# Four blocks in one pipelined kernel: normalisation on VectorE instead of POOL, and the terms of q and k sent in two halves

## The chip, the cores and the metric

One core of one Trainium2 chip. The metric is the time of one execution on the device in microseconds; the numbers given are medians of several runs, and the profile is of one further run.

## The reference

Eight sequences of 512 positions and 128 channels go through four residual blocks, each on the layer-normalised activations (mean and variance over the channels, eps 1e-5, no gain):

```python
x = x + attn_a(layernorm(x))   # 16 heads of 8, causal softmax(q k^T / sqrt(8)) v, then W_O
x = x + ffn(layernorm(x))
x = x + attn_b(layernorm(x))   # the same with rotary positions on q and k, scale 1/sqrt(128)
x = x + ffn(layernorm(x))

def ffn(x):                    # x_prev is x moved by one position
    xr, xk = mu_r*x + (1-mu_r)*x_prev, mu_k*x + (1-mu_k)*x_prev
    return sigmoid(xr @ W_r.T) * (square(relu(xk @ W_k.T)) @ W_v.T)
```

All inputs and the result are float32.

## The kernel before

A unit is one sequence in one layer (attention and the ffn behind it): 16 units, 0 to 7 without rotation and 8 to 15 with it (`turned`). Positions are cut into 4 tiles of 128, the 16 heads into 4 groups of 4. Everything is one software pipeline written out by hand: `body(u)` runs for u from -3 to 17 on every engine, has 4 slots (s) of 12 steps (i), and in each step each engine issues what its own list says for that slot and step. The engines share only semaphores, so the order inside one engine is fixed and an instruction that waits holds up all that stand behind it on that engine.

TensorE does per step a piece of the first pass of scores (`pass1`, group s of unit u), whose row maxima VectorE takes (`row_max`, with a custom reduction), and a piece of the second pass (`pass2`, two slots behind), whose exponentials ScalarE takes (`exps`). At four steps of a slot it multiplies masked exponentials with v (`times_v`). Both passes have rings of three banks: step i of pass 1 needs the maxima of step i-3, and of pass 2 the exponentials of step i-3. The list `ROUNDS` places the other products and transposes, all through one bank, `shared`: transposes of the first normalisation (`xn_t`, for unit u+2, slot 1), of the second (`fx_t`, for unit u-2, slot 1, step 9), the projections, the maxima (`max_t`, step 4 of each slot), and the ffn's products `fk` (slot 1, step 11), `fr` and `fv` (slot 2). Each round waits until the round before it has been taken out of `shared`.

For more than bf16 accuracy q and k are split into three bf16 parts (`parts`): ScalarE casts the leading part (`cast_part` k=0), POOL subtracts it (`rest` k=0, to `qk_rest`), ScalarE casts the second (`cast_part` k=1), POOL subtracts again for the third (`rest` k=1). SyncE's queue writes them out as 6 terms for q (side 0) and 6 for k (side 1) with three DMAs a side (`send_terms`, `TERM_RUNS`), and fetches them back head by head into `aug` (`fetch_terms`). The row maxima are also split into three parts on POOL (`split_max`), transposed (`max_t`), copied by ScalarE (`nmax_t`), and put into the rows behind the terms by four DMAs (`put_max`). SyncE's order in a body is: fetch group 1, maxima of group 3 of the unit before, fetch 2, maxima 0, fetch 3, `send_terms(u+1)`, maxima 1, fetch group 0 of u+1, maxima 2, `swap(u+2)`.

The normalisation: VectorE makes statistics (`stats`, L698) and mean and variance (`mean_var`, L706), POOL the reciprocal deviation with a power (`inv_std`, L867 and L869) and then the normalised tiles, four instructions of 128x128 (`normalise`, L878), which TensorE transposes. The first (`first_normalise`, from `x_sb`, for unit u+2) stands in slot 0, step 8 of POOL; the second (from `x_mid`, for unit u-2) in slot 1, step 6. `x_mid` is made by `add_attn` on VectorE (L739).

In units with rotation ScalarE copies q and k out (`qk`), SyncE swaps halves (`qk_sw`), VectorE multiplies by the cosines (`rotate_cos`, L751), and POOL multiplies the swapped half by the sines and adds (`rotate`, L895 and L899, in slot 0 step 10, behind a mask). ScalarE's first cast (slot 1, step 1) waits for that; behind the casts stand `exps` and the copy of xn_t (L548). POOL also masks the exponentials on the diagonal (`mask`, L858, 16 a unit).

Of the kernel before, what the change touches and what calls it, by code (L numbers as in the profile page):

```python
# [11 lines left out]
P = 128  # L12
# [42 lines left out]
    [(3, "vproj", 0, 0), (4, "max_t", -1, 3), (6, "attn_t", -2, 0), (10, "oproj", -2, 0)],  # L55
    [(3, "xn_t", 2, 0), (4, "max_t", 0, 0), (9, "fx_t", -2, 0), (11, "fk", -2, 0)],
    [(3, "fr", -2, 0), (4, "max_t", 0, 1), (8, "fv", -2, 0), (11, "qproj", 2, 0)],
    [(2, "onat", -1, 0), (4, "max_t", 0, 2), (7, "onat", -1, 1), (10, "kproj", 2, 0)],
# [40 lines left out]
def build(nc, x_d, w_d, wf_d, mu_d, rope_d, out_d):  # L99
    with ExitStack() as ctx:  # L100
# [138 lines left out]
        def _(sp):  # L239
# [24 lines left out]
            def send_terms(v):  # L264

                if not active(v):
                    return
                sp.wait_ge(part0, due(sp, (v + 1) * 2))
                sp.wait_ge(part1, due(sp, (v + 1) * 2))
                sp.wait_ge(part2, due(sp, (v + 1) * 2))  # L270
                for g in range(GROUPS):
                    sp.wait_ge(aug_in[g], due(sp, (v - 1) * 32))
                for side, t0, n, part, step in TERM_RUNS:
                    src = parts[:, part, side, :].unsqueeze(1).broadcast_to([P, n, SEQ]) if step == 0 \
                        else parts[:, part:part + n, side, :]
                    sp.dma_start(terms_d[v % 2, side, t0:t0 + n].rearrange("t p n -> p t n"), src).then_inc(terms_out, 16)
# [240 lines left out]
        def _(act):  # L517
# [93 lines left out]
            def body(u):  # L611
                for s in range(SLOTS):
                    for i in range(STEPS):
# [10 lines left out]
                        if s == 1:  # L624
                            if i == 1:
                                cast_part(u + 1, 0, 0)
                                cast_part(u + 1, 0, 1)
                            if i == 2:
                                take(u + 2, "xn_t", 0)
                            if i == 4:  # L630
                                take(u, "max_t", 0)
# [5 lines left out]
                        if s == 2:  # L637
                            if i == 0:
                                take(u - 2, "fk", 0)
                            if i == 2:  # L640
                                take(u - 2, "fr", 0)
# [16 lines left out]
        def _(dve):  # L658
# [59 lines left out]
            def divide(v, k):  # L718
# [3 lines left out]
                if k == 0:  # L722
# [9 lines left out]
                    .then_inc(taken["onat"], 1)  # L732

            def add_attn(v):
                if not active(v):
# [26 lines left out]
            def body(u):  # L762
                if u == 0:
                    mix_weights()
                for s in range(SLOTS):
                    for i in range(STEPS):
                        row_max(u, s, i)
                        if s == 0:
                            if i == 4:
                                mean_var(u + 2, 0)  # L770
                            if i == 7:
                                rotate_cos(u + 1, 1)
                        if s == 1:
                            if i == 1:
                                add_attn(u - 2)
                            if i == 2:
                                stats(u - 2, 1, x_mid, 0)
                                stats(u - 2, 1, x_mid, 1)
                                stats(u - 2, 1, x_mid, 2)
                                stats(u - 2, 1, x_mid, 3)  # L780
                            if i == 3:
                                mean_var(u - 2, 1)
                        if s == 2:
                            if i == 8:
                                use_gate(u - 2)
                        if s == 3:
                            if i == 2:
                                divide(u - 1, 0)
                            if i == 5:
                                rotate_cos(u + 2, 0)  # L790
                            if i == 7:
# [23 lines left out]
        def _(pool):  # L815
# [54 lines left out]

            def normalise(v, which, x, t):

                if not active(v):
                    return
                if t == 0:
                    pool.wait_ge(ln_rstd[which], due(pool, v + 1))
                    pool.wait_ge(made["xn_t" if which == 0 else "fx_t"], due(pool, v))
                pool.tensor_scalar(xn[which][:, t * P:(t + 1) * P], x[:, t * P:(t + 1) * P], mv[which][:, t, 0:1],  # L878
                                   rstd[which][:, t:t + 1], ALU.subtract, ALU.mult).then_inc(ln_done[which], 1)

            def first_normalise(v, t):

                if active(v):
                    normalise(v, 0, x_at(v), t)

            def rotate(v, step):
# [40 lines left out]
            def body(u):  # L927
                for s in range(SLOTS):
                    for i in range(STEPS):
                        if s == 0:  # L930
# [6 lines left out]
                            if i == 7:  # L937
                                mask(u - 1, 2, 0)
                                inv_std(u + 2, 0)
                            if i == 8:  # L940
                                first_normalise(u + 2, 0)
                                first_normalise(u + 2, 1)
                                first_normalise(u + 2, 2)
                                first_normalise(u + 2, 3)
                            if i == 10:
# [3 lines left out]
                        if s == 1:  # L949
# [4 lines left out]
                            if i == 6:  # L954
                                mask(u - 1, 2, 3)
                                inv_std(u - 2, 1)
                                normalise(u - 2, 1, x_mid, 0)
                                normalise(u - 2, 1, x_mid, 1)
                                normalise(u - 2, 1, x_mid, 2)
                                normalise(u - 2, 1, x_mid, 3)  # L960
                                rest(u + 1, 0, 0)
# [82 lines left out]
```

## Time and profile before

| | |
|---|---|
| median of 3 runs | 781.04 us (780.31 to 785.73) |
| the profiled execution | 781.0 us, of which 779.3 us are the span |
| mean granted TensorE clock | 0.919 of full speed |
| instructions | 16852 |

The span runs from the first instruction to the last; what lies around it (1.7 us) is start and end. The profile gives busy time by engine, waits by who released whom, a chain of waits followed back from the last instruction, and the clock that was granted to TensorE in any stretch (1.00 is 2.4 GHz, 0.50 is 1.2 GHz).

### The profile page before, as it was taken

What the parts mean: (1) busy time and instruction counts of PE and PEld (TensorE: products, weight loads), DVE (VectorE), ACT (ScalarE), POOL (GpSimd) and SP (SyncE); (2) the same over time, 40 slices, a digit from 0 to 9 for tenths busy, and PEclk for the clock granted to TensorE, in tenths of its full rate; (3) what the DMA queues carried; (4) which work ended last, traced back from release to release, by engine and by line L of the source; (5) the groups of instructions that cost most, each with busy time, mean ns of one, the idle gap of its engine ahead of it and who ended that gap; (6) DMA issues with size and microseconds to landing.
All of it is one profiled execution on the core that took longest, in us unless ns stands there. A gap on an engine that the chain in (4) does not pass through costs nothing.

```text
span 779.3 us, 16852 instructions
## 1 busy us (share of the span) xinstructions
PE 665.1 (85%) x5440; PEld 300.7 (39%) x5440; DVE 530.1 (68%) x2427; ACT 498.3 (64%) x1073; POOL 499.1 (64%) x829
## 2 busy tenths in 40 slices
PE   2489898989898998979797997979799798989855
PEld 0123343434343444434343443434344343434333
DVE  3187785968678695959587694867769486777220
ACT  1247876877777786767576675767677586666710
POOL 7254757485857667685948768495786848554522
PEclk9999998999899999999798897979999797999975
DMA  6422313113131313223132322303232221310200
GB/s 199 141 77 70 124 43 112 55 51 116 41 106 44 123 44 124 70 94 80 43 103 70 124 70 94 77 25 124 69 124 71 94 76 46 104 42 24 83 13 13
DMA packets 52375, 62.36 MB, mean 80 GB/s; under 512 B 5056, under 2 KB 38720, under 8 KB 52160
## 3 DMA queue, kind: packets, MB, share of 16 engines
q1 hardware_dynamic: 52288, 61.30, 26.9%
q8 instruction: 43, 0.70, 0.4%
q14 instruction: 44, 0.36, 0.2%
HBM read 29.03 MB, written 27.26 MB: 72 GB/s over the span
## 4 chain that ended last, share of the span: by engine, by line
PE 52%; DVE 16%; POOL 15%; issue 6%; SPq 4%; ACT 4%; DMA 4%; POOLq 0%; ACTq 0%; DVEq 0%
PE pv L378 12%; PE p L346 10%; DVE spill L683 9%; POOL xn L878 7%; PE shared L450 7%; PE p L362 5%; PE shared L406 4%; PE shared L458 4%; SPq L298 3%; DMA aug<-nmax_t 3%; POOL rstd L869 2%; PE shared L411 2%; PE shared L443 2%; PE shared L465 2%; DVE bn L698 2%
## 5 line engine op out<-in xcount | busy, mean ns | idle before, releaser
L683 DVE CUSTOM_DVE_ANT_0 spill<-p,causal 128x128 bf16<-128x128 f32 (+3 forms) x1024 | 443.0, 485 | 183.2 <-PE p L346 180.7
L531 ACT ACTIVATE probs<-p 128x512 f32<-128x512 f32 (+2 forms) x768 | 364.3, 525 | 81.1 <-PE p L362 76.2
L346 PE MATMUL p<-aug 48*128 48x128 bf16 (+3 forms) x1024 | 242.3, 323 | 16.5 <-DMA aug<-terms 8.7
L362 PE MATMUL p<-aug 51*128 51x512 bf16 (+3 forms) x1024 | 235.4, 319 | 7.3 <-DMA aug<-nmax_t 6.3
L858 POOL TENSOR_SCALAR_AFFINE_SELECT probs<-probs 128x512 f32<-128x512 f32 x256 | 161.2, 637 | 97.4 <-ACT probs L531 97.3
L378 PE MATMUL pv<-probs,v_aug 128*32 128x512 f32 (+3 forms) x2048 | 198.0, 460 | 0.0
L346 PEld LDWEIGHTS p<-aug 48*128 48x128 bf16 x1024 | 71.6, 97 | 206.6 <-DVE rmax L683 123.4
L683 DVE DVE_READ_ACCUMULATOR2_ANT rmax<- 128x1 f32 x1024 | 84.5, 83 | 0.0
L362 PEld LDWEIGHTS p<-aug 51*128 51x128 bf16 x1024 | 72.8, 97 | 25.7 <-DMA aug<-nmax_t 10.8
L378 PEld LDWEIGHTS pv<-probs,v_aug 128*32 128x32 f32 x2048 | 41.2, 110 | 56.7 <-issue 48.1
L450 PE MATMUL shared<-fx,w_mix 128*128 128x512 f32 x64 | 52.3, 965 | 3.9 <-ACT fx L584 3.0
L918 POOL TENSOR_TENSOR x_sb<-gated,x_mid 128x512 f32<-128x512 f32 x16 | 20.6, 1286 | 50.1 <-DVE gated L759 50.1
L878 POOL TENSOR_SCALAR xn<-x_sb,mv,rstd 128x128 f32<-128x128 f32 x64 | 50.6, 803 | 1.7
L878 POOL TENSOR_SCALAR xn<-x_mid,mv,rstd 128x128 f32<-128x128 f32 x64 | 50.0, 794 | 1.7
L417 PE MATMUL shared<-ident_b,nmax_p 128*12 128x128 bf16 x256 | 25.4, 223 | 27.2 <-ACT xn_t L548 24.9
L406 PE MATMUL shared<-xn_t,w_all 128*128 128x512 f32 x64 | 40.7, 721 | 5.6 <-ACT xn_t L548 3.0
L584 ACT COPY fx<-shared 128x512 f32<-128x512 f32 x16 | 9.4, 588 | 50.8 <-PE shared L443 50.8
L575 ACT COPY nmax_t<-shared 12x512 bf16<-12x512 bf16 x64 | 36.3, 568 | 8.6 <-PE shared L417 8.5
L443 PE MATMUL shared<-ident,xn 128*128 128x128 f32 x64 | 15.1, 379 | 28.4 <-POOL xn L878 28.4
L908 POOL TENSOR_TENSOR qk_rest<-qk_rot,parts 128x512 f32<-128x512 f32 x32 | 37.0, 1158 | 3.4 <-ACT parts L606 3.4
L417 PEld LDWEIGHTS shared<-ident_b,nmax_p 128*12 128x12 bf16 x256 | 15.8, 88 | 60.1 <-POOL nmax_p L849 32.4
L867 POOL TENSOR_TENSOR ve<-mv,eps_t 128x4 f32<-128x4 f32 x32 | 6.4, 199 | 49.9 <-DVE mv L706 49.9
(65 smaller groups left out, 694.5 us busy)
## 6 DMA issues: line engine op xcount, KB each, us to landing
aug<-terms SPq DMA_DIRECT2D x128, 192.0 KB, 3.5
terms<-parts SPq DMA_DIRECT2D x32, 384.0 KB, 3.1
terms<-parts SPq DMA_DIRECT2D x32, 256.0 KB, 3.2
terms<-parts SPq DMA_DIRECT2D x32, 128.0 KB, 3.1
aug<-nmax_t SPq DMA_DIRECT2D x256, 3.0 KB
qk_sw<-qk SPq DMA_DIRECT2D x16, 256.0 KB, 3.7
x_sb<-in_x SPq DMA_DIRECT2D x8, 256.0 KB, 5.8
out<-x_sb SPq DMA_DIRECT2D x8, 256.0 KB, 3.0
```

The source lines that it names most:

```text
L346: last = pe.matmul(out[:, n_, :], aug[row:row + TERM_ROWS, 0, pair, qt * P:(qt + 1) * P], aug[row:row + TERM_ROWS, 1, pair, 0:length], sta ...
L362: last = pe.matmul(p2[:, i % RING, m * width:(m + 1) * width], aug[row:row + AUG_ROWS, 1, pair, kt * P:(kt + 1) * P], aug[row:row + AUG_RO ...
L378: last = pe.matmul(pv[OW * j:OW * (j + 1), kt * P:SEQ], v_operand(v, kt, g, j), probs[g % 2][:, j, P_OFF[kt]:P_OFF[kt] + SEQ - kt * P], st ...
L406: last = pe.matmul(shared[:, :], weight(v, w), xn_t[v % 2][:, :], start=True, stop=True)
L417: last = pe.transpose(shared_b[0:4 * PARTS, tile_t(t)], nmax_p[:, t, :, :, :].rearrange("p a b k -> p (a b k)"), ident_b[:, :])
L450: last = pe.matmul(shared[:, :], w_mix[:, 1, old, :], fx[:, 1 - old:1 - old + SEQ], start=(old == 0), stop=(old == 1))
L531: act.activation(dst, src, ACT.Exp).then_inc(exp_done, 1)
L575: act.copy(nmax_t[:, :], shared_b[0:4 * PARTS, 0:SEQ]).then_inc(taken[name], 1)
L683: last = dve.tensor_tensor_reduce(out=spill[:, g % 2, GH * P * (qt * (qt + 1) // 2) + j * length:GH * P * (qt * (qt + 1) // 2) + (j + 1) * ...
L858: pool.affine_select(out=blk, in_=blk, compare_op=ALU.is_ge, fill=0.0, base=0, pattern=[[0, GH], [1, P]], channel_multiplier=-1).then_inc( ...
L878: pool.tensor_scalar(xn[which][:, t * P:(t + 1) * P], x[:, t * P:(t + 1) * P], mv[which][:, t, 0:1], rstd[which][:, t:t + 1], ALU.subtract ...
L908: pool.tensor_tensor(qk_rest[:, half], qk_rot[:, half], parts[:, 0, side, :], ALU.subtract).then_inc(rest0, 1)
```

## The change

- `normalise` and `first_normalise` go from POOL to VectorE: the same four 128x128 instructions, with the same waits, in the same slots and steps (0, 8 and 1, 6). `inv_std` stays on POOL.
- `send_terms` waits for each side's parts by itself: q's three DMAs go out when q's three parts are there, and then k's.
- VectorE: `add_attn`, `stats` and `mean_var` of the second normalisation one step earlier in slot 1; `rotate_cos(u + 2, 0)` from step 5 to step 1 of slot 3.
- TensorE: `xn_t` from step 3 to 2 of slot 1, `fr` from step 3 to 1 of slot 2. ScalarE: the cast of k's leading part from step 1 to 2 of slot 1, behind the copy of xn_t; the taking of `fr` from step 2 to 1 of slot 2.

```diff
-    [(3, "xn_t", 2, 0), (4, "max_t", 0, 0), (9, "fx_t", -2, 0), (11, "fk", -2, 0)],
-    [(3, "fr", -2, 0), (4, "max_t", 0, 1), (8, "fv", -2, 0), (11, "qproj", 2, 0)],
+    [(2, "xn_t", 2, 0), (4, "max_t", 0, 0), (9, "fx_t", -2, 0), (11, "fk", -2, 0)],
+    [(1, "fr", -2, 0), (4, "max_t", 0, 1), (8, "fv", -2, 0), (11, "qproj", 2, 0)],
...
-                sp.wait_ge(part0, due(sp, (v + 1) * 2))
-                sp.wait_ge(part1, due(sp, (v + 1) * 2))
-                sp.wait_ge(part2, due(sp, (v + 1) * 2))
                 for g in range(GROUPS):
                     sp.wait_ge(aug_in[g], due(sp, (v - 1) * 32))
-                for side, t0, n, part, step in TERM_RUNS:
+                for at, (side, t0, n, part, step) in enumerate(TERM_RUNS):
+                    if at % PARTS == 0:
+                        sp.wait_ge(part0, v * 2 + side + 1)
+                        sp.wait_ge(part1, v * 2 + side + 1)
+                        sp.wait_ge(part2, v * 2 + side + 1)
...
                             if i == 1:
                                 cast_part(u + 1, 0, 0)
-                                cast_part(u + 1, 0, 1)
                             if i == 2:
                                 take(u + 2, "xn_t", 0)
+                                cast_part(u + 1, 0, 1)
...
+            def normalise(v, which, x, t):
+
+                if not active(v):
+                    return
+                if t == 0:
+                    dve.wait_ge(ln_rstd[which], v + 1)
+                    dve.wait_ge(made["fx_t" if which else "xn_t"], v)
+                dve.tensor_scalar(xn[which][:, t * P:(t + 1) * P], x[:, t * P:(t + 1) * P], mv[which][:, t, 0:1],
+                                  rstd[which][:, t:t + 1], ALU.subtract, ALU.mult).then_inc(ln_done[which], 1)
...
+                            if i == 8:
+                                first_normalise(u + 2, 0)
+                                first_normalise(u + 2, 1)
+                                first_normalise(u + 2, 2)
+                                first_normalise(u + 2, 3)
                         if s == 1:
-                            if i == 1:
+                            if i == 0:
                                 add_attn(u - 2)
-                            if i == 2:
+                            if i == 1:
                                 stats(u - 2, 1, x_mid, 0)
...
-                            if i == 3:
+                            if i == 2:
                                 mean_var(u - 2, 1)
+                            if i == 6:
+                                normalise(u - 2, 1, x_mid, 0)
+                                normalise(u - 2, 1, x_mid, 1)
+                                normalise(u - 2, 1, x_mid, 2)
+                                normalise(u - 2, 1, x_mid, 3)
...
                         if s == 3:
+                            if i == 1:
+                                rotate_cos(u + 2, 0)
                             if i == 2:
                                 divide(u - 1, 0)
-                            if i == 5:
-                                rotate_cos(u + 2, 0)
```

The rest of the diff takes `normalise` and its eight calls out of POOL's list and moves ScalarE's taking of `fr`.

## Rows read from the trace of the kernel before

**Rows 1.** The page, busy time of each engine over the span (part 1).
```profile
PE 665.1 (85%) x5440; PEld 300.7 (39%) x5440; DVE 530.1 (68%) x2427; ACT 498.3 (64%) x1073; POOL 499.1 (64%) x829
```
**Rows 2.** The list of waits: who waited for whom, us in total, times, longest.
```profile
PEld shared L443 <- POOL xn L878: 34.1, 16, 7.2
...
ACT parts L606 <- POOL qk_rot L899: 29.6, 8, 3.9
...
PE shared L417 <- ACT xn_t L548: 24.9, 8, 3.5
```
**Rows 3.** The chain in order of time: start, us, what.
```profile
121.43 1.04 POOL rstd L869
...
290.34 1.04 POOL rstd L869
...
653.00 1.04 POOL rstd L869
```
**Rows 4.** Timeline of POOL, 409 to 460 us: start, us, instruction [idle before].
```profile
415.27 3.21 POOL L878 TENSOR_SCALAR xn<-x_sb,mv,rstd 128x128 f32<-128x128 f32 x4
...
419.05 2.37 POOL L895 TENSOR_TENSOR qk_rest<-qk_sw,rope 128x1024 f32<-128x1024 f32 x1
421.56 2.36 POOL L899 TENSOR_TENSOR qk_rot<-qk_rot,qk_rest 128x1024 f32<-128x1024 f32 x1
...
425.32 0.23 POOL L849 TENSOR_TENSOR nmax_p<-nmax_r,nmax_p 128x16 bf16<-128x16 f32 x1
...
427.52 3.13 POOL L878 TENSOR_SCALAR xn<-x_mid,mv,rstd 128x128 f32<-128x128 f32 x4
```
**Rows 5.** Timeline of ScalarE, the same stretch.
```profile
415.98 1.75 ACT L531 ACTIVATE probs<-p 128x384 f32<-128x384 f32 x4
...
424.00 1.14 ACT L606 CAST parts<-qk_rot 128x512 bf16<-128x512 f32 x2 [3.92 <-POOL qk_rot L899]
```
**Rows 6.** Timeline of TensorE, the same stretch: max_t, fx_t and fk.
```profile
426.26 0.59 PE L417 MATMUL shared<-ident_b,nmax_p 128*12 128x128 bf16 x4 [3.50 <-ACT xn_t L548]
...
430.70 1.11 PE L443 MATMUL shared<-ident,xn 128*128 128x128 f32 x4 [0.22 <-POOL xn L878]
...
432.66 3.02 PE L450 MATMUL shared<-fx,w_mix 128*128 128x512 f32 x4
```
**Rows 7.** Timeline of TensorE in a later body: fx_t and fk.
```profile
568.47 0.66 PE L443 MATMUL shared<-ident,xn 128*128 128x128 f32 x4 [0.55 <-POOL xn L878]
...
569.97 1.96 PE L450 MATMUL shared<-fx,w_mix 128*128 128x512 f32 x4 [0.41 <-ACT fx L584]
```
**Rows 8.** Stretches of 3 us: busy time by engine, then granted clock, DMA share, GB/s.
```profile
424.00:427.00 3.00, 0.74 (x6) 0.47 (x8) 0.00 (x0) 3.00 (x7) 2.69 (x8) 0.59 0.00 0
...
430.00:433.00 3.00, 2.69 (x19) 1.50 (x16) 1.48 (x5) 1.22 (x4) 3.00 (x4) 0.50 0.01 2
```
**Rows 9.** Timeline of VectorE and TensorE in a body without rotation, 238 to 254 us.
```profile
247.66 0.37 DVE L706 BATCH_NORM_AGGREGATE mv<-bn 128x2 f32<-128x6 f32 x4
...
249.36 0.55 DVE L683 CUSTOM_DVE_ANT_0 spill<-p,causal 128x384 bf16<-128x384 f32 x1
...
252.78 0.66 PE L443 MATMUL shared<-ident,xn 128*128 128x128 f32 x4 [2.53 <-POOL xn L878]
```
**Rows 10.** Single lines (min, median, max ns, starts), then groups by line (busy us, mean ns).
```profile
L807 DVE TENSOR_SCALAR w_mix<-w_ffn,mu x2: 283/286/288, 19.3 to 19.7; 128x128 f32<-128x128 f32 x2
L807 DVE TENSOR_SCALAR w_mix<-w_ffn,not_mu x2: 281/282/283, 19.5 to 19.9; 128x128 f32<-128x128 f32 x2
...
L878 POOL TENSOR_SCALAR xn<-x_mid,mv,rstd 128x128 f32<-128x128 f32 x64 | 50.0, 794 | 1.7
...
L450 PE MATMUL shared<-fx,w_mix 128*128 128x512 f32 x64 | 52.3, 965 | 3.9 <-ACT fx L584 3.0
...
L588 ACT ACTIVATE k_relu<-shared 128x512 f32<-128x512 f32 x16 | 9.5, 593 | 6.8 <-PE shared L450 6.8
```
**Rows 11.** Timeline of SyncE's queue at the start: the first six term transfers.
```profile
26.30 3.85 SPq L276 DMA_DIRECT2D terms<-parts  x6
```
**Rows 12.** The cosine product on VectorE: all sixteen, then one from the timeline, 409 to 460 us.
```profile
L751 DVE TENSOR_TENSOR qk_rot<-qk,rope x16: 686/687/852, 314.2 to 644.5; 128x512 f32<-128x512 f32 x16
...
416.19 0.85 DVE L751 TENSOR_TENSOR qk_rot<-qk,rope 128x512 f32<-128x512 f32 x1
```

More of the change, by code:

```diff
@@ L732, in divide, with first_normalise @@
                     .then_inc(taken["onat"], 1)
+            def normalise(v, which, x, t):
[6 more added lines that the diff above has]
+                                  rstd[which][:, t:t + 1], ALU.subtract, ALU.mult).then_inc(ln_done[which], 1)
+            def first_normalise(v, t):
+                if active(v):
+                    normalise(v, 0, x_at(v), t)
             def add_attn(v):
@@ L772, in body @@
                                 rotate_cos(u + 1, 1)
+                            if i == 8:
[3 more added lines that the diff above has]
+                                first_normalise(u + 2, 3)
                         if s == 1:
+                            if i == 0:
+                                add_attn(u - 2)
                             if i == 1:
-                                add_attn(u - 2)
-                            if i == 2:
                                 stats(u - 2, 1, x_mid, 0)
@@ L869, in inv_std @@
                 pool.tensor_tensor(rstd[which][:, :], ve[which][:, :], mhalf[:, :], ALU.pow).then_inc(ln_rstd[which], 1)
[L871 to L884, printed above, removed]
             def rotate(v, step):
@@ L939, in body @@
                                 inv_std(u + 2, 0)
[L940 to L944, printed above, removed]
                             if i == 10:
@@ L956, in body @@
                                 inv_std(u - 2, 1)
[L957 to L960, printed above, removed]
                                 rest(u + 1, 0, 0)
```

## Prediction

> **What bounds the kernel now.** I read the page's busy shares first: TensorE is busy 85% of the span and every other engine between 64% and 68% [rows 1], so the question is only when TensorE stands still and why. The list of waits answers it. Apart from short waits for VectorE's maxima, what TensorE waits for longest at a time is POOL's normalisation (34.1 us before the weight loads of fx_t, once in each of 16 bodies) and, in the 8 bodies that rotate q and k, ScalarE's copy of xn_t (24.9 us), while ScalarE itself waits 29.6 us for POOL's rotation [rows 2]. The reader should see that both lead to POOL, in slots 0 and 1 of the body.
>
> The chain in order of time gives the period: the reciprocal deviations of the second normalisation start at 121.43, 290.34 and 653.00, so four bodies without rotation take 42.2 us each and the eight with it 45.3 us [rows 3]. Then I followed one body with rotation, 409 to 436 us. POOL normalises x of unit u+2 for 3.2 us, then masks, rotates for 2.37 and 2.36 us until 423.9, splits the maxima until 425.55 and only at 427.52 starts the second normalisation, 3.13 us [rows 4]. ScalarE is free from 420.1 but its next instruction, the cast of q's leading term, waits 3.92 us for the rotation [rows 5]. The copy of xn_t stands behind it, so TensorE sits idle 3.50 us before max_t; fx_t starts at 430.70, and the two-tap product fk after it takes 3.02 us [rows 6]. In another body the same fk took 1.96 us [rows 7]; the difference is the granted clock, 0.50 (the 1.2 GHz level) in 430 to 433, after 424 to 427 in which TensorE had worked 0.74 of 3 us [rows 8]. So each stop is paid twice.
>
> In a body without rotation TensorE waits 2.53 us before fx_t for the same normalisation, with VectorE just ahead of it: mean and variance end at 248.03, and the seventh maximum's work ends where the eighth starts, 249.36 [rows 9].
>
> **The normalisation itself.** POOL loses 8 instructions of 794 ns a body, 6.3 us [rows 10]. VectorE gains 8 of a form the trace does not show (two per-partition scalars, f32, 128x128). The nearest row is the mixing of the weights, one such scalar and one operation: up to 288 ns each, and the four of them started at 19.3, 19.5, 19.7 and 19.9 [rows 10]. So four cost 0.8 us if they overlap like these and 1.15 us if they do not; I take 0.9, since these are queued back to back too. VectorE's load rises by 1.8 us a body, from about 33 (530 us over 16 bodies), which is no bound in a period of 39 or 40 us. VectorE is strictly in order, so what stands behind the new instructions is the rest of the row maxima, and through them TensorE's first pass.
>
> First normalisation (slot 0, step 8): POOL began it at 415.27, so the scalars were there by then; VectorE reaches step 8 after its cosine product (416.19) and one maximum, at about 417.6. It does not wait, and costs its 0.9 us in a stretch where VectorE has almost no idle time.
>
> Bodies with rotation, step by step. With 3.2 us off POOL, its mask must wait for the exponential of step 7, which ends at about 416.4 [rows 5]; 0.6 us of mask (what lies between the first two of [rows 4]) and the two rotations then end near 421.9 instead of 423.9. ScalarE casts q then, and xn_t no longer waits for the cast of k (0.57 us of the 1.14 [rows 5]), so max_t, which ScalarE released at 426.26, could go 2.6 us earlier, at 423.7. POOL's own path to max_t, 1.63 us from the end of the rotation to the end of the split, gives 423.5. So 0.9 of the 3.5 us stays. POOL needs 1.97 us more to reach the second normalisation's scalars [rows 4]: 425.5. VectorE, late by its first normalisation, ends the maxima of step 6 at about 425.7, so it hardly waits; four instructions take it to 426.6, and fx_t starts at 426.7, 4.0 us earlier. With the clock kept, fx_t to the end of fk takes 3.46 us as in [rows 7], so fk ends at 430.2 and not at 435.7: 5.5 us. Some of the eight already lose less to the clock, so I take 5.3 each, **42.4 us**.
>
> Bodies without rotation: the steps of add_attn, statistics and mean one earlier take one pair of maxima out from ahead of the mean, which pays for the 0.9 us that slot 0 put there; the scalars stay at about 249.5. The seventh maximum ends 0.75 us later, at 250.1, and the four instructions at 251.0: fx_t starts 1.7 us earlier. fk at 1.96 instead of a mean of 3.27 (52.3 us over 16 bodies [rows 10]) gives 1.3 more: 3.0 us in 7 bodies (five early, two late), **21 us**. What is late next is VectorE, not POOL.
>
> Head and tail: the first normalisation and the last stand alone on the path and each shrink from 3.13 to 0.9: **4.4 us**.
>
> **Terms sent apart.** The six issues took 3.85 us [rows 11]. Now the three for q go when q's third part is there, one POOL instruction before k's, so three issues (1.9 us) and what queues behind them on SyncE (put_max, the next fetch) come earlier; k's three wait where all six waited before, with the same instructions queued behind them. In steady bodies all of this is hidden: the fetch lands several us before its first product. For the first unit it is on the path, less about 0.7 us because the cast of k now stands behind the copy of xn_t; with a little in the second unit, **2 us**.
>
> **Steps moved.** The cast of k's leading term goes behind one exponential and the copy of xn_t, about 1.1 us; POOL's subtraction of q's part (1.2 us) and a mask cover it. xn_t one step earlier on TensorE: its bank is released by add_attn, also one earlier; nothing. The cosine product from step 5 to step 1 of slot 3 waits for ScalarE's copy of q, which is issued a step before: between a gain of 0.3 and a loss of 0.3; taken as 0. fr two steps earlier comes onto the heels of fk's ReLU, which must release the bank: 0 to 0.59 us (one ReLU [rows 10]); I take 0.3 in 15 bodies, **4 us lost**. The gate then also goes ahead of one exponential; it is within that.
>
> **What stays of the clock's cost.** About 1 us of idle remains around max_t and fx_t in a body, and some bodies will still fall to 1.2 GHz: I take a quarter of 15 at 1.5 us, **6 us lost**.
>
> Sum: 42.4 + 21 + 4.4 + 2 - 4 - 6 = 59.8. The profiled run took 781.0 us (span 779.3 and 1.7 around it), the median of three 781.04, so no correction: **721 us**. If the losses to clock and fr are absent it is 711; the ends of the other bounds (0.8 to 1.15 us for four instructions, fr, the cosine product: 0.5 us a body either way) make its own range 704 to 733.
>
> **The rivals.** (a) The clock falls in every body as before, since about 1 us of idle is enough. Then only the moved waits count: about 1.4 us is lost again in each of 15 bodies, of which 6 us are already in the sum: 736. For: in 424 to 427 the clock was already falling at the first work after the stop; against: the remaining idle is a quarter to a third of the old.
>
> (b) VectorE and POOL get in each other's way. The only VectorE operation with both operands in SBUF, the cosine product, took 852 ns while POOL normalised and 687 ns otherwise [rows 12]: 0.17 us, and it did not wait for the POOL instruction that was under way. At that price the rival is empty. If instead VectorE stands until a running POOL instruction ends, the first normalisation loses up to 1.8 us against the rotation (2.37 us [rows 4]) and the second about half of POOL's subtraction of parts, some 0.6: 8 x 1.8 + 15 x 0.6 = 23, giving 744. The Trainium skill, "SBUF — State Buffer", section "Who interferes with whom", states just such a rule: a one-source f32 instruction of this kind on VectorE may take the port pair that it shares with GpSimd, and the later of the two blocks for the whole instruction. By that rule 744; the trace's one collision does not show such a block, though for another form.
>
> (c) Slower: the same place, but each of the four instructions waits anew because POOL's next one gets in between. Slot 0 then pays two rotations and a mask, about 5 us, slot 1 about 3. That turns 5.3 saved into 2.7 lost in eight bodies, and 3.0 saved into about 1 lost in seven: 721 + 64 + 28 = 813. It decides from 4 us of such waiting a body. Only the 0.17 us above bears on it, against.
>
> (d) The rotation is held by something else (the swapped q and k, or the exponential), so the stop before max_t stays. Then bodies with rotation save about 2.2 us: 746. The cast's 3.92 us wait named POOL in all eight, against it.
>
> **How the numbers follow.** Chances: forecast 0.60, (a) 0.14, (b) 0.10, (d) 0.05, (c) 0.08, no change that shows 0.03. The range takes the forecast's spread and (a), (b), (d): 703 to 747. A measurement of this kernel can tell about 1% from no change. Faster by over 1%: 0.89, within 1%: 0.03, slower: 0.08.
>
> **What would show it.** After: ScalarE's wait before the cast of q about 1.8 us, not 3.9; TensorE's waits for normalisation below 10 us in all; VectorE's instructions near 0.2 us apart; granted clock mean above 0.96; period near 40 with rotation and 39 without. Wrong if VectorE's new instructions last over 0.6 us each, if row maxima wait for POOL's scalars, or if the granted clock still falls in every body.

## The result, and the profile after

The changed kernel takes 788.9 us (median of 8 runs, 786.88 to 790.34) where the kernel before, timed beside it, takes 781.84 (780.14 to 785.81): a ratio of 1.0081, 95% interval 1.0055 to 1.0106. 721 had been forecast. The profiled execution has a span of 785.2 us, and the granted clock is 0.920, as before (0.919).

The page's busy shares of the changed kernel, to be read against [rows 1]:

```profile
PE 661.6 (84%) x5440; PEld 298.9 (38%) x5440; DVE 612.3 (78%) x2555; ACT 499.4 (64%) x1073; POOL 406.6 (52%) x701
```

POOL lost 92.5 us of busy time with its 128 normalising instructions. VectorE gained 82 us, not the 29 of the forecast (16 x 1.8). The groups by line (busy us, mean ns of one) say where they are (89.8 together; neighbours overlap a little, which the busy time counts once, and the rest of VectorE lost some):

```profile
L742 DVE TENSOR_SCALAR xn<-x_sb,mv,rstd 128x128 f32<-128x128 f32 x64 | 51.0, 856 | 3.0 <-POOL rstd L895 3.0
L742 DVE TENSOR_SCALAR xn<-x_mid,mv,rstd 128x128 f32<-128x128 f32 x64 | 38.8, 666 | 3.0 <-POOL rstd L895 3.0
```

An instruction that was to last 0.29 us lasts 0.67 and 0.86 in the mean. That is no steady slowness. One body with rotation, the timeline of VectorE and POOL from 421 to 431 us (start, us, instruction, idle before it):

```profile
423.85 5.49 DVE L742 TENSOR_SCALAR xn<-x_sb,mv,rstd 128x128 f32<-128x128 f32 x4
429.26 0.68 DVE L684 CUSTOM_DVE_ANT_0 spill<-p,causal 128x512 bf16<-128x512 f32 x1
...
422.99 0.82 POOL L884 TENSOR_SCALAR_AFFINE_SELECT probs<-probs 128x512 f32<-128x512 f32 x1 [1.39 <-ACT probs L532]
423.79 2.35 POOL L906 TENSOR_TENSOR qk_rest<-qk_sw,rope 128x1024 f32<-128x1024 f32 x1
426.28 2.39 POOL L910 TENSOR_TENSOR qk_rot<-qk_rot,qk_rest 128x1024 f32<-128x1024 f32 x1
428.63 0.63 POOL L884 TENSOR_SCALAR_AFFINE_SELECT probs<-probs 128x512 f32<-128x512 f32 x1
```

The same four of VectorE one at a time (line 742, min/median/max of those in a stretch that holds just one, and its start):

```profile
L742 DVE TENSOR_SCALAR xn<-x_sb,mv,rstd x1: 2373/2373/2373, 423.8 to 423.8; 128x128 f32<-128x128 f32 x1
...
L742 DVE TENSOR_SCALAR xn<-x_sb,mv,rstd x1: 334/334/334, 426.1 to 426.1; 128x128 f32<-128x128 f32 x1
...
L742 DVE TENSOR_SCALAR xn<-x_sb,mv,rstd x1: 2358/2358/2358, 426.4 to 426.4; 128x128 f32<-128x128 f32 x1
...
L742 DVE TENSOR_SCALAR xn<-x_sb,mv,rstd x1: 661/661/661, 428.7 to 428.7; 128x128 f32<-128x128 f32 x1
```

Lay the two lists on top of each other. The first normalising instruction starts just behind POOL's first rotation instruction (423.79) and ends with it (426.1). The second slips in where POOL stands 0.14 us between its two, and lasts 0.33. The third stands until the second rotation instruction ends, and the fourth through the mask behind it. So 1.1 us of work takes 5.5, and the row maxima behind it start at 429.26. What this does to TensorE, in its timeline of the same stretch, and in a table of windows (busy time by engine, then granted clock, DMA share, GB/s):

```profile
430.09 0.37 PE L347 MATMUL p<-aug 48*128 48x128 bf16 x2 [5.42 <-DVE rmax L684]
...
439.83 0.66 PE L444 MATMUL shared<-ident,xn 128*128 128x128 f32 x4 [1.36 <-DVE xn L742]
```

```profile
424.00:427.00 3.00, 0.67 (x7) 0.27 (x5) 3.00 (x3) 1.04 (x3) 2.86 (x2) 1.00 0.30 94
428.00:434.00 6.00, 3.91 (x19) 1.12 (x20) 5.73 (x22) 1.90 (x4) 2.71 (x7) 0.50 0.02 4
```

The stop of 3.50 us before max_t [rows 6] is gone; a stop of 5.42 before the first pass has come up a few steps ahead of it, and the clock falls to 0.50 behind it as it did behind the old one [rows 8]. A body without rotation pays in slot 1, where POOL goes on to subtract q's part (L919) the moment the scalars are there (timeline of VectorE, POOL and TensorE from 247 to 256 us):

```profile
250.57 2.93 DVE L742 TENSOR_SCALAR xn<-x_mid,mv,rstd 128x128 f32<-128x128 f32 x4
...
249.96 1.16 POOL L919 TENSOR_TENSOR qk_rest<-qk_rot,parts 128x512 f32<-128x512 f32 x1
251.07 0.64 POOL L884 TENSOR_SCALAR_AFFINE_SELECT probs<-probs 128x512 f32<-128x512 f32 x1
251.68 1.15 POOL L919 TENSOR_TENSOR qk_rest<-qk_rot,parts 128x512 f32<-128x512 f32 x1
...
253.55 1.12 PE L444 MATMUL shared<-ident,xn 128*128 128x128 f32 x4 [2.10 <-DVE xn L742]
```

TensorE's stop before fx_t is 2.10 us there, after 2.53 [rows 9], with another engine's name on it. The list of waits (total, times, longest) shows the exchange for the whole program:

```profile
PE p L347 <- DVE rmax L684: 47.9, 23, 5.4
...
PEld shared L444 <- DVE xn L742: 30.0, 15, 5.1
...
ACT parts L607 <- POOL qk_rot L910: 2.3, 1, 2.3
...
PE shared L418 <- ACT xn_t L549: 0.3, 1, 0.3
```

Against [rows 2]: the copy of xn_t no longer holds TensorE (24.9 to 0.3), nor the rotation ScalarE (29.6 to 2.3), but the row maxima hold TensorE for 47.9 us, seven times 5.4 of which are stops like the one above (the eighth rotation has no first normalisation beside it), and the second normalisation for 30.0 where it was 34.1. The starts of fx_t give the periods, as the chain did in [rows 3]: first, fifth, thirteenth and last body, of the kernel before and then of the changed one (timelines of TensorE).

```profile
125.75 0.47 PE L443 MATMUL shared<-ident,xn 128*128 128x128 f32 x1 [2.53 <-POOL xn L878]
...
294.65 0.54 PE L443 MATMUL shared<-ident,xn 128*128 128x128 f32 x2 [2.53 <-POOL xn L878]
...
657.31 0.69 PE L443 MATMUL shared<-ident,xn 128*128 128x128 f32 x2 [1.43 <-POOL xn L878]
...
762.18 0.47 PE L443 MATMUL shared<-ident,xn 128*128 128x128 f32 x1 [6.86 <-POOL xn L878]
```

```profile
124.79 0.44 PE L444 MATMUL shared<-ident,xn 128*128 128x128 f32 x2 [2.10 <-DVE xn L742]
...
297.32 0.59 PE L444 MATMUL shared<-ident,xn 128*128 128x128 f32 x2 [2.10 <-DVE xn L742]
...
674.42 0.44 PE L444 MATMUL shared<-ident,xn 128*128 128x128 f32 x2 [1.40 <-DVE xn L742]
...
769.85 0.47 PE L444 MATMUL shared<-ident,xn 128*128 128x128 f32 x1 [4.76 <-DVE xn L742]
```

Four periods without rotation went from 42.2 to 43.1 us each, eight with it from 45.3 to 47.1, and the last three together from 104.9 to 95.4. So 3.6 + 14.4 us were lost, 9.4 won back in the last bodies, where POOL does not rotate any more, and 1.0 and 1.8 won before and after all that: but for rounding 5.9, the difference of the spans (785.2 and 779.3).

### The profile page after: what moved, and what is told of

Same layout as the page of the kernel before. It is cut to its first block, busy times and chain, and to the rows that moved or that the text cites. A ratio compares the mean times of both kernels' runs of the same rounds, so it can differ in the third digit from the quotient of the medians.

```text
span 785.2 us, 16868 instructions
## 1 busy us (share of the span) xinstructions
PE 661.6 (84%) x5440; PEld 298.9 (38%) x5440; DVE 612.3 (78%) x2555; ACT 499.4 (64%) x1073; POOL 406.6 (52%) x701
## 4 chain that ended last, share of the span: by engine, by line
PE 60%; DVE 23%; issue 5%; ACT 4%; DMA 3%; SPq 3%; POOL 2%; POOLq 0%; ACTq 0%; DVEq 0%
PE pv L379 16%; PE p L347 12%; DVE xn L742 11%; DVE spill L684 8%; PE p L363 6%; PE shared L451 6%; PE shared L407 4%; PE shared L459 4%; SPq L299 2%; PE shared L412 2%; PE shared L427 2%; DMA aug<-nmax_t 2%; PE shared L466 2%; PE shared L418 2%; PE shared L400 1%
## 5 line engine op out<-in xcount | busy, mean ns | idle before, releaser
L347 PE MATMUL p<-aug 48*128 48x128 bf16 (+3 forms) x1024 | 241.1, 319 | 61.6 <-DVE rmax L684 47.9
L884 POOL TENSOR_SCALAR_AFFINE_SELECT probs<-probs 128x512 f32<-128x512 f32 x256 | 163.8, 645 | 125.2 <-ACT probs L532 125.0
L379 PE MATMUL pv<-probs,v_aug 128*32 128x512 f32 (+3 forms) x2048 | 200.5, 465 | 0.0
L921 POOL TENSOR_TENSOR parts<-qk_rest,parts 128x512 bf16<-128x512 f32 x32 | 36.9, 1155 | 32.5 <-ACT parts L610 30.9
L742 DVE TENSOR_SCALAR xn<-x_sb,mv,rstd 128x128 f32<-128x128 f32 x64 | 51.0, 856 | 3.0 <-POOL rstd L895 3.0
L451 PE MATMUL shared<-fx,w_mix 128*128 128x512 f32 x64 | 48.3, 898 | 2.0 <-ACT fx L585 1.5
L858 POOL CAST nmax_p<-rmax 128x16 bf16<-128x16 f32 x64 | 13.6, 212 | 64.4 <-DVE rmax L684 64.4
L407 PE MATMUL shared<-xn_t,w_all 128*128 128x512 f32 x64 | 40.7, 721 | 4.5 <-ACT xn_t L549 3.0
L919 POOL TENSOR_TENSOR qk_rest<-qk_rot,parts 128x512 f32<-128x512 f32 x32 | 37.0, 1156 | 8.2 <-ACT parts L607 8.2
L742 DVE TENSOR_SCALAR xn<-x_mid,mv,rstd 128x128 f32<-128x128 f32 x64 | 38.8, 666 | 3.0 <-POOL rstd L895 3.0
L459 PEld LDWEIGHTS shared<-w_mix,fx 128*128 128x128 f32 x256 | 29.8, 191 | 17.4 <-ACT k_relu L589 17.4
```

What stands on the lines that cost most here:

```text
L347: last = pe.matmul(out[:, n_, :], aug[row:row + TERM_ROWS, 0, pair, qt * P:(qt + 1) * P], aug[row:row + TERM_ROWS, 1, pair, 0:length], sta ...
L379: last = pe.matmul(pv[OW * j:OW * (j + 1), kt * P:SEQ], v_operand(v, kt, g, j), probs[g % 2][:, j, P_OFF[kt]:P_OFF[kt] + SEQ - kt * P], st ...
L407: last = pe.matmul(shared[:, :], weight(v, w), xn_t[v % 2][:, :], start=True, stop=True)
L451: last = pe.matmul(shared[:, :], w_mix[:, 1, old, :], fx[:, 1 - old:1 - old + SEQ], start=(old == 0), stop=(old == 1))
L459: last = pe.matmul(shared[:, tile_t(t)], fx[:, at:at + P], w_mix[:, 0, old, :], start=(old == 0), stop=(old == 1))
L742: dve.tensor_scalar(xn[which][:, t * P:(t + 1) * P], x[:, t * P:(t + 1) * P], mv[which][:, t, 0:1], rstd[which][:, t:t + 1], ALU.subtract, ...
```

## The experiments

Theory P: a normalising instruction of VectorE stands until the POOL instruction under way ends, and each of the four does so anew. Rival L: VectorE simply has too much to do, so the maxima come late. Rival M: the moved steps cost the time. Each ratio is to the kernel before, timed beside the run, with its 95% interval.

**Normalisation back on POOL**, everything else as changed (`normalise` and its calls are POOL's again).

> The changed kernel with the normalisation put back on POOL and every other edit kept. Theory P (each of VectorE's normalising instructions stands until the POOL instruction under way has ended, about 4.3 us a body in slot 0 of bodies with rotation and 1.7 us in slot 1): the loss goes with the move, so the time is that of the kernel before less what the moved steps give, 774 to 783 us. Theory M (the moved steps and the terms sent apart cost, the normalisation does not): 788 us or more, since POOL's stops come back as well. Theory L (VectorE has too much to do in slots 0 and 1): 774 to 783 us, as P.

Measured: 779.57 us, ratio 0.9962 (0.9931 to 0.9994). The other edits, steps and terms together, are worth a few tenths of a per cent by themselves; rival M falls as the cause of the loss.

**Normalisation alone on VectorE**, everything else as before.

> The kernel before with the normalisation alone moved to VectorE, same slots and steps; no other edit. Theory P: the same waits of about 5.4 and 2.9 us for four instructions in the bodies with rotation, 785 to 800 us. Theory M: with the moved steps gone the gain that was forecast shows, 720 to 735 us. Theory L: 785 to 795 us.

Measured: 811.63, ratio 1.0381 (1.0333 to 1.0428). The longest instruction on x_sb is 2373 ns here too. The loss belongs to the move of the normalisation, and the other edits (steps and terms) take 22.7 us of it back in the changed kernel. The time lies above the range of every theory, P's by 11.6 us: TensorE's weight loads for fx_t wait 42.6 us for the second normalisation here, 30.0 in the changed kernel, and that had not been in the forecast.

**First normalisation earlier**: in slot 0 it goes from step 8 to step 6, ahead of the cosine product, so that it is through before POOL rotates. No instruction is removed.

```diff
-                            if i == 7:
-                                rotate_cos(u + 1, 1)
-                            if i == 8:
+                            if i == 6:
                                 first_normalise(u + 2, 0)
...
+                            if i == 7:
+                                rotate_cos(u + 1, 1)
```

> The changed kernel with VectorE's first normalisation two steps earlier, at step 6 of slot 0, where POOL has just ended the reciprocal deviations and waits for an exponential; the same work on every engine. Theory P: its four instructions take about 1.1 to 1.5 us in all bodies instead of 5.4 in those with rotation; the clock no longer falls there; 4 us in each of 8 bodies: 750 to 760 us. Theory L: VectorE's work and order in the slot are the same but for two maxima, so 785 to 790 us and the four instructions still take over 4 us. Theory M: 785 to 790 us.

Measured: 761.77, ratio 0.9740 (0.9696 to 0.9785), 1.8 us above the range that P gave. The instructions on x_sb (min/median/max) and those on x_mid, which were not touched:

```profile
L742 DVE TENSOR_SCALAR xn<-x_sb,mv,rstd x64: 334/342/732, 8.9 to 591.4; 128x128 f32<-128x128 f32 x64
...
L742 DVE TENSOR_SCALAR xn<-x_mid,mv,rstd x64: 333/671/1204, 122.9 to 744.2; 128x128 f32<-128x128 f32 x64
```

Only those that no longer meet the rotation became short. VectorE has the same list of instructions to do, so rival L falls.

**Both normalisations clear of POOL**: the kernel above, and POOL also waits in slot 1 until VectorE's second normalisation is through before it subtracts.

```diff
                                 inv_std(u - 2, 1)
+                                if active(u - 2):
+                                    pool.wait_ge(ln_done[1], (u - 1) * TILES)
                                 rest(u + 1, 0, 0)
```

> As the one before, and POOL also waits in slot 1 until VectorE has made the second normalisation, before it goes on to the subtractions. Theory P: the second normalisation's four instructions take 1.1 us instead of 2.6 to 2.9 in all 16 bodies, so 1.5 us in each and some of the clock's fall go as well: 722 to 740 us. Theory L: a wait more on POOL, nothing less on VectorE: no better than the one before.

Measured: 716.37 (714.49 to 718.20), ratio 0.9156 (0.9111 to 0.9202), clock 0.972; better than the range that P gave. The instructions, the waits for them, the stop before max_t, and the starts of fx_t in bodies 1, 5 and 13:

```profile
L742 DVE TENSOR_SCALAR xn<-x_sb,mv,rstd x64: 334/343/732, 8.9 to 552.5; 128x128 f32<-128x128 f32 x64
...
L742 DVE TENSOR_SCALAR xn<-x_mid,mv,rstd x64: 336/341/347, 122.4 to 696.9; 128x128 f32<-128x128 f32 x64
```

```profile
POOL qk_rest L919 <- DVE xn L742: 18.6, 13, 1.8
ACT parts L607 <- POOL qk_rot L910: 14.7, 8, 2.3
...
PEld shared L444 <- DVE xn L742: 8.7, 8, 5.1
```

```profile
123.54 0.44 PE L444 MATMUL shared<-ident,xn 128*128 128x128 f32 x2 [0.28 <-DVE xn L742]
...
278.15 0.44 PE L444 MATMUL shared<-ident,xn 128*128 128x128 f32 x2 [0.28 <-DVE xn L742]
...
436.61 0.38 PE L418 MATMUL shared<-ident_b,nmax_p 128*12 128x128 bf16 x4 [1.03 <-ACT xn_t L549]
...
603.60 0.44 PE L444 MATMUL shared<-ident,xn 128*128 128x128 f32 x2
```

A wait added to POOL, which stands 18.6 us for it in 13 bodies together, makes the program 45 us faster than the kernel above. The periods are 38.7 us without and 40.7 with rotation, close to the 39 and 40 forecast for the change.

**Waits only.** VectorE's list stays exactly that of the changed kernel; POOL waits before the rotation and before the subtraction.

```diff
+                                if active(u + 2):
+                                    pool.wait_ge(ln_done[0], (u + 3) * TILES)
                                 rotate(u + 1, 1)
```

> The changed kernel with VectorE's list untouched; only POOL gets two waits: it holds the rotation (slot 0) and the subtractions (slot 1) until VectorE has made the normalisation that stands there. Theory P: with POOL idle while VectorE normalises, each four take 1.1 us; the waits cost POOL about 1.1 us each, of which the one ahead of the rotation is on the path of bodies with rotation: 718 to 735 us. Theory L: VectorE does what it did in the changed kernel and POOL waits more: 788 us or more.

Measured: 735.90, ratio 0.9378 (0.9350 to 0.9407), 0.9 us above P's range. With nothing but waits on another engine the instructions on x_sb fall to 332/342/464 ns, and those on x_mid to 330/339/347, and 53 us go. This is the plainest evidence for P: no order on VectorE was changed and no work removed. It stays 20 us behind the both-clear kernel, most of it in the bodies with rotation (42.7 us instead of 40.7; its fx_t starts at 278.90 and 620.29 in bodies 5 and 13), where the rotation now waits for VectorE's step 8 (8.6 us over 7 bodies).

**Another form of instruction**: the normalisation as `scalar_tensor_tensor`, the reciprocal deviation as a second, broadcast tensor.

> The changed kernel with the same normalisation written with two tensor operands, both in SBUF (the deviations repeated along the tile as the second), in the same places. Theory P in its wide form (any VectorE instruction that reads two tensors from SBUF or writes in the fast form stands until POOL's instruction ends): four take 5.4 us against the rotation as before, 785 to 800 us. Theory P in its narrow form (only the one-tensor f32 form blocks; the cosine product with two tensors lost 0.17 us against POOL in the kernel before): four take 1.0 to 1.6 us everywhere, 718 to 735 us. Theory L: 785 to 795 us.

Measured: 793.23, ratio 1.0109 (1.0079 to 1.0139); on x_sb 336/438/2435 ns. A form with two tensor inputs is held as long, so P is not a matter of the two-scalar form alone.

**Clear, without the moved steps**: the kernel before with the normalisation on VectorE, at step 6, and POOL's wait.

> The kernel before with the normalisation on VectorE clear of POOL (first at step 6 of slot 0, POOL waiting in slot 1), and without the moved steps and the terms sent apart. If the moved steps matter little, as with the normalisation on POOL (2.6 us), 714 to 724 us. If they are what lets VectorE keep up, as the 22.7 us between the normalisation alone and the whole change suggest, 735 to 745 us.

Measured: 725.46, ratio 0.9233 (0.9198 to 0.9267). This lies between the two ranges, nearer the first. The steps moved and the terms sent apart are together worth 9 us once the collisions are gone (716.4 with them), more than the 2.6 with POOL normalising.

**Clear, `fr` back at step 3.**

> The version clear of POOL (716.4 us) with fr back at step 3 of slot 2 on TensorE and ScalarE. The prediction put fr's move at 0.3 us lost in each of 15 bodies: 710 to 714 us. If the move gains (the bank is free earlier for max_t, and VectorE has its gap in one piece): 718 to 724 us.

Measured: 715.90 (713.97 to 719.99), ratio 0.9134 (0.9096 to 0.9172): not told apart from `fr` at step 1.

**Rotation in pieces**: each of POOL's two rotation instructions of the changed kernel is cut into two halves.

```diff
-                    pool.tensor_tensor(qk_rot[:, :], qk_rot[:, :], qk_rest[:, :], ALU.add).then_inc(rope_done, 1)
+                    for h in range(2):
+                        hs = slice(h * SEQ, (h + 1) * SEQ)
+                        last = pool.tensor_tensor(qk_rot[:, hs], qk_rot[:, hs], qk_rest[:, hs], ALU.add)
+                    last.then_inc(rope_done, 1)
```

> The changed kernel, but each of POOL's two rotation instructions (1024 elements, 2.35 to 2.39 us) is cut into two of 512. Theory P (each normalising instruction of VectorE stands until the POOL instruction under way ends): no instruction on x_sb stands longer than about 1.3 us (2.4 us in the changed kernel), the four take about 3 us beside a rotation instead of 5.4, and the program gains up to 8 x 2.4 = 19 us: 768 to 782 us. Rival (VectorE stands until POOL's whole sequence, rotation and mask, is through, whatever its pieces): the four still take 5 us or more and the time stays at 786 to 794 us. Rival (the two only share bandwidth): each instruction is slowed in proportion, no instruction stands near 1.2 us, and the time stays too.

Measured: 777.64, ratio 0.9908 (0.9876 to 0.9940). POOL does a little more work for the same result, and the program is 11.3 us faster. VectorE's four in one body, and POOL's halves beside them (timelines):

```profile
421.89 3.98 DVE L742 TENSOR_SCALAR xn<-x_sb,mv,rstd 128x128 f32<-128x128 f32 x4
...
421.83 2.49 POOL L908 TENSOR_TENSOR qk_rest<-qk_sw,rope 128x512 f32<-128x512 f32 x2
424.46 2.54 POOL L915 TENSOR_TENSOR qk_rot<-qk_rot,qk_rest 128x512 f32<-128x512 f32 x2
```

The four last 1296, 1297, 335 and 1282 ns: three halves, and one slipped into the gap at 424.3. No instruction stands longer than 1302. So the length of the hold is that of one POOL instruction, not of POOL's sequence, and no sharing in proportion. I had put the four at 3 us; between two halves without a semaphore none slips through, so it is 4.0; the period with rotation falls from 47.1 to 45.7 us, and 8 x 1.4 = 11.2 is about the gain that was measured.

**Both engines normalise**: as in the both-clear kernel, but POOL does tiles 0 and 1 while VectorE does 2 and 3.

> The both-clear kernel (716.4 us), but POOL normalises tiles 0 and 1 and VectorE tiles 2 and 3, both from the same moment, so that VectorE's normalising instruction meets POOL's subtract-and-multiply instead of its rotation, rest or masks. If any POOL instruction keeps VectorE out (theory P in its wide form), VectorE's two take about 0.8 us each, ending with POOL's (0.8 us each); 724 to 736 us. If POOL's subtract-and-multiply is of a kind that leaves VectorE alone, as the cosine product of the kernel before suggested with its 852 ns beside it, VectorE's two stay at 0.33 to 0.40 us each, and the time is set by POOL's two of 0.8 us: 718 to 730 us. The duration of VectorE's two, not the time, tells them apart.

Measured: 729.62, ratio 0.9301 (0.9242 to 0.9360). Min/median/max:

```profile
L742 DVE TENSOR_SCALAR xn<-x_sb,mv,rstd x32: 345/370/396, 8.9 to 562.5; 128x128 f32<-128x128 f32 x32
L900 POOL TENSOR_SCALAR xn<-x_sb,mv,rstd x32: 786/864/1312, 9.0 to 563.2; 128x128 f32<-128x128 f32 x32
...
L742 DVE TENSOR_SCALAR xn<-x_mid,mv,rstd x32: 340/384/472, 121.1 to 708.7; 128x128 f32<-128x128 f32 x32
```

The time fits both ranges; the durations decide. In this trace the two engines' instructions do overlap: in one body POOL's runs from 112.17 to 113.04 us and VectorE's second from 112.37 to 112.76, so it ends while POOL's is still under way. Beside POOL's subtract-and-multiply VectorE's instruction loses 0.13 us at most, not the 0.5 that a hold of a whole POOL instruction of 0.8 us would cost. P is therefore not true of every POOL instruction: rotation, subtraction of parts and mask hold VectorE, the normalisation does not.

**Clear, terms sent together again.**

> The both-clear kernel (716.4 us) with the terms of q and k sent together again, as in the kernel before. If sending them apart is worth what the prediction gave it (2 us at most): 716 to 719 us. If the moved and parted transfers matter more once the clock is high: above 721 us. Theory P gives nothing for it.

Measured: 719.08 (718.25 to 726.21), ratio 0.9198 (0.9122 to 0.9274). The interval overlaps that of the both-clear kernel (0.9111 to 0.9202); 2.7 us between the medians agrees with the 2 of the forecast and can't be told from none.

## Why the prediction was wrong

**The step that failed** is "The normalisation itself" with what rivals (b) and (c) said of it. Four instructions were put at 0.9 us from a row of VectorE at 19 us, when POOL had nothing to do [rows 10]. Clear of POOL they do take 1.0 to 1.1. At their place they take 5.4 beside the rotation, up to 2.9 beside the subtractions and 1.5 beside a mask. The first of the signs of being wrong, over 0.6 us each, came true in the mean of both groups (0.86 and 0.67). Rival (c) had named this course: five microseconds in slot 0, three in slot 1. It got 0.08, because of one row, the cosine product's 0.85 us while POOL normalised [rows 12]. That row was right (the cosine product takes 685 to 691 ns everywhere in the changed kernel) and said nothing of the case: the POOL instruction in it was the subtract-and-multiply, beside which VectorE's normalising instruction loses 0.13 us at most by the run with both engines normalising. The change takes that very instruction off POOL and leaves VectorE to meet the rotation, the subtraction and the mask, for which there was no row. An unknown cost had been bounded by the nearest row, as it should be, but nearness was judged by VectorE's instruction and not by POOL's; the upper bound should have been POOL's longest instruction at that place, 2.37 us, four times over.

The Trainium skill, "SBUF — State Buffer", section "Who interferes with whom", says that an instruction of either engine may take a port pair that the two share, and that the later one then blocks entirely instead of sharing. The 2373 ns beside a POOL instruction of 2.35 us agree with it. It also says that a VectorE instruction with one SBUF input outside the fast modes does not contend, and the statistics (268 to 295 ns each, all 128 of the changed kernel, among them 4 beside the rotation's add and 28 beside a mask) agree. The only POOL instructions that it excepts are those that do not read SBUF, and only against a VectorE instruction with two inputs. The subtract-and-multiply reads it, and there the measurement decides: 340 to 472 ns beside it.

**Rival (c)'s price.** It gave 813; 788.9 was measured. A body with rotation was to lose 2.7 us and lost 1.8; one without was to lose about 1 and lost 0.9 in the four early ones. The largest difference is in the last three, which (c) counted as losing, but in which the change gained 9.4 in all.

**What was right.** With the collisions away, by a first normalisation two steps earlier and one wait on POOL, and all else as changed, 716.4 us stand against the 721 forecast, and the steps can be read off one by one. ScalarE's wait before the cast of q: 14.7 us over 8, 1.84 each, forecast 1.8. The stop left before max_t: 1.03, forecast 0.9. Periods 38.7 and 40.7, forecast 39 and 40. The granted clock 0.972, forecast above 0.96. TensorE's weight loads wait 8.7 us for the normalisation, forecast below 10. So what bounds the kernel, what the moved work frees and what it is worth were sized well. The closeness of the total is in part luck: the last three periods together fell from 104.9 to 93.7 us, more than was booked for them, and the steps moved, which give some of it, had been booked as no gain. None of it could show in the changed kernel, whose VectorE was late.

**Small terms.** The 4 us booked as lost to `fr` do not show (715.9 and 716.4, in runs that spread over 4 to 6 us). The steps moved earlier had been booked as covering VectorE's 0.9 us in slot 0; with the terms they are worth 9 us in the clear kernel and 22.7 in the colliding one, presumably because mean and variance, and fx_t with them, would otherwise stand still further back on a VectorE that is already late. The longer wait for the second normalisation without them (42.6 us after 30.0) fits, but which of the edits does it was not tried. The terms sent apart: not told from 2 us nor from 0. At the start the first six leave at 23.85 us (SyncE's queue in the changed kernel), 2.45 earlier than in [rows 11], but the first normalisation is faster there too:

```profile
23.85 3.85 SPq L277 DMA_DIRECT2D terms<-parts  x6
```

The upper end of the forecast's own range, 733, does not follow from the half microsecond a body that it names, which gives about 729; nothing rests on it.

**The cost in the clock** went as rival (a) feared, but for another reason: the stop did not shrink, it moved, and behind a stop of 5.42 us the clock fell as behind one of 3.50. Rival (a) itself, a clock that falls in every body behind the small stops that are left, is not what the both-clear kernel shows: a stop of 1.03 to 1.06 us before max_t stays in seven of its bodies with rotation, and between 300 and 600 us the granted clock is 1.00 in every stretch of 40 us but one (0.91, from 420 to 460).

## What to carry to other kernels

When work goes from GpSimd to VectorE, look which instructions of GpSimd will run at that very moment: where they hold VectorE out, the price of the moved instruction is not its own duration but up to that of the one it meets, and this can come again for each instruction of VectorE. A row of the same VectorE form without that partner, or with another, does not price it; the timeline of the engine that loses the work does, since its next instruction moves up into the gap. And the cure can be a wait: holding GpSimd back for a microsecond or two and issuing VectorE's work two steps earlier together turned 0.8% slower into 8.4% faster here.

## What the runs showed that had not been expected

Which of GpSimd's instructions hold VectorE depends on their kind: the rotation's multiply and add (2.35 and 2.39 us), the subtraction of parts (1.16) and the mask (0.63) do, the two-scalar subtract-and-multiply (0.79) hardly does. It also goes the other way. In the both-clear kernel the cosine product of VectorE came between a mask and the rotation, in seven of its eight bodies with rotation (timelines of VectorE and POOL in one):

```profile
429.04 1.02 DVE L767 TENSOR_TENSOR qk_rot<-qk,rope 128x512 f32<-128x512 f32 x1
...
428.88 0.64 POOL L884 TENSOR_SCALAR_AFFINE_SELECT probs<-probs 128x512 f32<-128x512 f32 x1 [1.39 <-ACT probs L532]
429.49 2.79 POOL L906 TENSOR_TENSOR qk_rest<-qk_sw,rope 128x1024 f32<-128x1024 f32 x1
```

The cosine product, 0.69 us when alone, lasts 1.02 behind a mask that ends at 429.5, and the rotation instruction behind it 2.79 instead of 2.35. There whoever comes later waits.

Beside the subtract-and-multiply that is not so. In the run with both engines normalising the cosine product starts 0.13 us after POOL's second instruction (436.20), runs its 0.68 us, and it is POOL's, which came first, that takes 1.31. In the kernel before it also started 0.13 us after one (416.06); there POOL's ran its 0.79 and the cosine product lost 0.17 [rows 12]. The lines of the run with both engines, then the one of the kernel before:

```profile
L900 POOL TENSOR_SCALAR xn<-x_sb,mv,rstd x2: 864/1086/1308, 435.3 to 436.2; 128x128 f32<-128x128 f32 x2
436.32 0.68 DVE L767 TENSOR_TENSOR qk_rot<-qk,rope 128x512 f32<-128x512 f32 x1
...
L878 POOL TENSOR_SCALAR xn<-x_sb,mv,rstd x2: 795/796/798, 415.3 to 416.1; 128x128 f32<-128x128 f32 x2
```

Each of the two is the same in seven bodies of its trace. So this kind of POOL instruction is also the one that can be made to wait although it had started, and it holds VectorE only for a part of its time. Why it differs from the others stays open.
